# A small product of 49 groups moved from one stage of a graph network to another

## The diff under test

The edge product leaves the attention stage and becomes part of the steps of the second SAGE stage: one group per step. It now has one PSUM bank for the turned rows and one for the product (before two of each), two output buffers (before four), loads of one group (before eight groups), and an output tensor of its own. Two PSUM banks are added to the SAGE stage's four.

```diff
+    def load(self, sp):
+        def stage(g, h, b):
+            need(sp, self.turned, g - 1)
...
+                sp.dma_start(self.rows[b][:, :, :].rearrange("p j a -> p (j a)"),
+                             self.edge_attr[bass.ds(g * W, W), :].rearrange("(p j) a -> p (j a)", j=G)
+                             ).then_inc(self.row_in[b], 16)
...
+    def store(self, sp):
+        def stage(g, h, b):
+            sp.wait_ge(self.taken, g + 1)
+            sp.dma_start(self.k.edge_part[bass.ds(g * W, W), :].rearrange("(p j) d -> p (j d)", j=G),
+                         self.out[b][:, :]).then_inc(self.stored[b], 16)
...
+    def turn(self, pe):
...
+                pe.wait_ge(self.row_in[b], (h + 1) * 16)
+                rows = self.rows[b]
+            need(pe, self.copied, g)
+            for j in range(G):
+                last = self.nc.tensor.transpose(self.turn_bank[0:self.A, j * T:(j + 1) * T], rows[:, j, :],
+                                                self.k.ident[:, :])
+            last.then_inc(self.turned, 1)
...
+    def copy(self, act):
+        def stage(g, h, b):
+            need(act, self.multiplied, g - 1)
+            act.wait_ge(self.turned, g + 1)
+            self.nc.scalar.activation(self.turned_rows[b][:, :], self.turn_bank[0:self.A, :],
+                                      ACT.Copy).then_inc(self.copied, 1)
...
+    def product(self, pe):
+        def stage(g, h, b):
+            pe.wait_ge(self.copied, g + 1)
+            need(pe, self.taken, g)
+            multiply_rows(self.nc, self.bank, self.turned_rows[b], self.k.we[:, :], self.multiplied)
...
+    def take(self, act):
+        def stage(g, h, b):
+            if not (isinstance(h, int) and h <= 0):
+                act.wait_ge(self.stored[b], h * 16)
+            act.wait_ge(self.multiplied, g + 1)
+            self.nc.scalar.activation(self.out[b][:, :], self.bank[:, :], ACT.Copy).then_inc(self.taken, 1)
...
-                steps(sp, k.NG, LAG, lambda at: rounds(at, [(0, load), (3, load_x), (LAG, store)]))
+                steps(sp, k.NG, LAG, lambda at: rounds(at, [(0, load), (0, edges.load(sp)), (3, load_x), (4, edges.store(sp)), (LAG, store)]))
+                edges.finish(sp)
...
-                steps(pe, k.NG, LAG, lambda at: rounds(at, [(2, turn_s), (1, turn_d), (3, mul_a), (2, mul_b)]))
+                steps(pe, k.NG, LAG, lambda at: rounds(at, [
+                    (2, turn_s), (1, turn_d), (2, edges.product(pe)), (3, mul_a), (1, edges.turn(pe)), (2, mul_b)]))
...
-                    (5, lambda g, h, b: ln.root(act, k.eps[:, 0:1], g, b)), (2, copy_base), (1, copy_own), (3, relu),
+                    (5, lambda g, h, b: ln.root(act, k.eps[:, 0:1], g, b)), (2, edges.take(act)), (1, edges.copy(act)),
+                    (2, copy_base), (1, copy_own), (3, relu),
...
-                for guests in AHEAD[1:] + BESIDE:
-                    edges.on_pe(pe, guests)
+                for _ in range(4):
                     sc.pe_scan(pe)
                 for n in range(M // 4):
-                    edges.on_pe(pe, LAST)
                     pe.wait_ge(factors, n + 1)
...
-                edges.on_pe(pe, edges.groups + 1 - edges.pe_n)
```

## The computation

```python
x = _layernorm(x + sage_twice(x))                 # h[src], segment sum, Wl, Wr, relu, twice
x = _layernorm(x + gat(x, edge_type))             # attention: segment max, exp, segment sum
x = _layernorm(x + gcn(x))
e = (edge_feat @ We1 + be1) @ We2 + be2           # 25000 x 16 -> 25000 x 128
msg = jax.nn.relu(e + node_feat[src])
h = (1.0 + eps) * node_feat + segment_sum(msg, dst)
```

## Baseline

| what | value |
|---|---|
| time, median of three runs | 2690.64 us |
| profiled execution, its own time | 2693.2 us |
| span of its trace | 2691.5 us |
| PE / DVE / ACT / POOL busy | 81% / 76% / 68% / 61% |
| second SAGE stage, stretch 1040 to 1080 us | PE 26.63, DVE 35.37, ACT 27.50, POOL 31.66 us busy of 40; granted clock 0.96; DMA share 0.72 at 200 GB/s |
| edge product, first and last matmul start | 1437.1 and 1617.0 us |

### One profiled run, no edit

How to read it: one execution, slowest core, us unless ns; L and a number is a source line. 1 busy time by engine, 2 the same in 40 slices (tenths; PEclk the granted TensorE clock), 3 DMA queues, 4 the chain that set the end, 5 groups by cost and what they waited for, 6 DMA issues and landing times. The chain is left out here.

```text
span 2691.5 us, 61156 instructions
## 1 busy us (share of the span) xinstructions
PE 2170.9 (81%) x12396; PEld 1640.2 (61%) x12396; DVE 2034.2 (76%) x5246; ACT 1837.2 (68%) x6996; POOL 1639.9 (61%) x1703
## 2 busy tenths in 40 slices
PE   1599999999997666669998898979998888778882
PEld 0266666666665566545555577868887555556551
DVE  6789999999999688869996646858998334367672
ACT  0389999999999466655553434648988666667772
POOL 1177776676764777667770012348785777737776
PEclk9599999999999799979996558989999999989997
DMA  1067888888887577745552218987776788744441
GB/s 37 8 215 256 260 262 267 262 262 267 261 271 249 164 204 195 187 129 149 146 148 82 79 70 258 329 236 222 235 235 211 225 242 246 231 142 120 121 127 41
DMA packets 644426, 514.94 MB, mean 191 GB/s; under 512 B 87643, under 2 KB 528338, under 8 KB 644324
## 3 DMA queue, kind: packets, MB, share of 16 engines
q1 hardware_dynamic: 599986, 426.23, 50.9%
q0 software_dynamic: 43904, 87.26, 12.7%
q10 hardware_dynamic: 462, 0.60, 0.1%
HBM read 259.32 MB, written 256.90 MB: 192 GB/s over the span
## 5 line engine op out<-in xcount | busy, mean ns | idle before, releaser
L965 POOL DMA_INDIRECT dn_XD<-x,dn_ends x196 | 195.6, 998 | 157.1 <-DMA x_own<-dn_XD 107.6
L2214 POOL DMA_INDIRECT out<-gi_OUT,gi_now x196 | 232.6, 1187 | 95.9 <-issue 50.3
L965 POOL DMA_INDIRECT dn_XS<-x,dn_ends x196 | 204.8, 1045 | 99.4 <-DMA dn_ends<-ends_i 52.6
L840 POOL DMA_INDIRECT lg_XS<-tab,lg_src_now x196 | 203.7, 1039 | 85.2 <-issue 57.9
L1044 PE MATMUL dn_bank<-pair_mix,dn_YT 128*128 128x256 f32 x784 | 195.2, 392 | 55.4 <-DVE dn_YT L1149 55.4
L822 POOL DMA_INDIRECT gc_XS<-tab,gc_src_now x196 | 200.8, 1024 | 53.8 <-issue 45.7
L879 ACT ACTIVATE dn_sp_square<-dn_Y 128x128 f32<-128x128 f32 x784 | 230.4, 303 | 2.0 <-DVE dn_Y L1180 2.0
L822 POOL DMA_INDIRECT s_XS<-tab,s_src_now x196 | 191.2, 976 | 56.0 <-issue 44.0
L822 POOL DMA_INDIRECT ga_XS<-tab,ga_src_now x196 | 186.2, 950 | 61.9 <-issue 56.4
L1044 PEld LDWEIGHTS dn_bank<-pair_mix,dn_YT 128*128 128x128 f32 x784 | 140.9, 189 | 92.2 <-DVE dn_YT L1149 76.4
L1605 PE MATMUL ga_bank<-w_cat,ga_DFT 128*128 128x396 f32 x392 | 156.1, 522 | 5.0 <-DVE ga_Z L1684 4.5
(11 more groups left out here) (405 smaller groups left out, 7682.2 us busy)
## 6 DMA issues: line engine op xcount, KB each, us to landing
dn_X<-x SPq DMA_DIRECT2D x98, 256.0 KB
tab<-dn_X1R SPq DMA_DIRECT2D x98, 256.0 KB
tab<-dn_H1R SPq DMA_DIRECT2D x98, 256.0 KB
tab<-dn_X2R SPq DMA_DIRECT2D x98, 256.0 KB
tab<-dn_X3R SPq DMA_DIRECT2D x98, 256.0 KB
x_own<-dn_XD SPq DMA_DIRECT2D x98, 128.0 KB, 3.2
tab<-dn_HR SPq DMA_DIRECT2D x98, 128.0 KB, 3.5
s_XD<-tab SPq DMA_DIRECT2D x49, 256.0 KB
```

What stands on the lines that cost most here:

```text
L840: pool.indirect_dma_start(self.bufs[b][:, j * T:(j + 1) * T], None, self.table, bass.IndirectOffsetOnAxis(ap=self.now[b][:, j:j + 1], axis ...
L965: pool.indirect_dma_start(buf[b][:, j * T:(j + 1) * T], None, x, bass.IndirectOffsetOnAxis(ap=ends[b][:, j, which:which + 1], axis=0)).the ...
L2214: pool.indirect_dma_start(out, bass.IndirectOffsetOnAxis(ap=now[b][:, j:j + 1], axis=0), OUT[b][:, j * T:(j + 1) * T], None, bounds_check= ...
```

## On the chip

The kernel now needs 0.71% less time.

The changed kernel takes 2670.26 us (median of seven runs, 2659.28 to 2679.06), the kernel before 2688.48 us (seven runs, 2681.16 to 2691.88): ratio 0.9929, 95% interval 0.9904 to 0.9954, so 19 us faster. The traced execution of after has a span of 2657.5 us, 34.0 less than before; a second trace of the same kernel has 2676.3 us.

The account below looks back on a forecast made before the run. Guest edge work was taken to bound the attention, GpSimd's gathers the SAGE stage, with a nearly as long TensorE-ScalarE loop. Saving 68 us less 33 us lost gave 35 us faster, 2656 us; range 2635 to 2685.

Parts of the forecast that it names:

- The attention: Attention stage: VectorE's waits behind the guest edge work shrink, 68 us saved in all.
- the first wait: Attention: VectorE's 14.46 us wait for transposes that TensorE reaches behind nine guest groups; about 1 left, 13.5 us saved.
- the scans' hand-overs: Attention's four scans: 28 short copies wait 22.1 us for TensorE; 1.6 us left, 20.5 us saved.
- the wait at the end: After attention: VectorE stands 41.29 us until the next stage's first product; 7 us left, 34 us saved.
- The loop: SAGE stage, row product to row product through ScalarE and TensorE: 4.08 us grows to 5.6 us with the edge work.
- the mean period of 5.75 us: SAGE stage: each step takes 5.75 us, 0.68 us more over 49 groups, so 33 us lost.
- The term beyond the loop: SAGE step: longer landings of the queues' transfers and the two output buffers could add 0.1 to 0.4 us.
- The base: SAGE stage before the change: GpSimd's gathers set a period of 5.07 us.
- The strongest way to slower: SAGE stage: late store of two groups before delays ScalarE; 6.7 us a period, 80 us lost, 2703 us; slower 0.10.

## Looking back

### Why the prediction was right in direction and too high in size

**The main cause.** The kernel became about 19 us faster (2688.48 to 2670.26 us, ratio 0.9929) because the attention lost 68.8 us of waiting behind edge work (202.7 to 133.9 us), of which the second SAGE stage gave back 50.1 us (247.0 to 297.1 us over 47 steps). Most of that loss came from the place of the edge work in the step order: with it put at the end of the step on TensorE and ScalarE, the same work and the same bytes, the scans took 257.7 us and the kernel 2631.85 us. What the order on either engine alone is worth was not measured.

**The attention: right.** Forecast were 68 us: 13.5 us of the first wait, 20.5 us of the scans' hand-overs, 34 us of the wait at the end. Measured were 13.2 (14.46 to 1.23), 20.5 (22.1 to 1.6) and 34.8 us (41.29 to 6.46), together 68.5 us. VectorE carries the stage's chain, so its waits for an engine that is busy with other work could be read straight from its rows.

**The loop: right at the full clock.** The forecast named it: row product, two copies of ScalarE, turn, edge product, product, turn of the edge rows, row product; 5.6 us. With the edge store issued one step sooner, steps with 2.4 GHz granted took 5.60 us. In that kernel four transposes more in the loop made such a step 6.04 us, lengthened the scans from 290.0 to 319.6 us and took the ratio to the kernel before from 0.9904 to 0.9997; a ScalarE copy more left the step at 5.61 us where the clock was full. In the changed kernel itself such steps took 5.60 us and more: the one behind a wait of 2.03 us for the store took 6.29.

**The step that failed: the mean period of 5.75 us, so 33 us lost.** It measured 6.32 us, and the loss was 50.1 us. The term beyond the loop was given to late landings alone, 0.1 to 0.4 us. They did come: from 920 to 1160 us ScalarE waited 45.6 us in all for the store of two groups before. But with that wait taken away by a sooner store the scans took 290.0 us, only 7.1 us less, and the time did not change measurably (2664.67 us). The larger term was TensorE's clock, which the forecast took as full throughout. In the kernel with the sooner store a step took 5.60 us where the granted clock was 1.00, 7.49 us where it was 0.72, and 6.17 us in the mean. Per 47 steps that divides the 50.1 us into about 16 us for the loop at full clock ((5.60 - 5.26) x 47), 27 us for stretches with the lower clock ((6.17 - 5.60) x 47), and 7 us for the store. This is an account read from steps; no run held the clock at its full level. The kernel before had a mean clock of 0.93 from 924 to 1128 us too, but its loop of 4.08 us lay over a microsecond below its mean step of 5.26 us, so it had room for slower stretches of TensorE; what they cost it was not taken apart.

The base was read from one step too, 5.07 us, where the mean of the stage was 5.26 us; that made the forecast loss about 9 us larger, and so hid part of the clock's term. With its own period of 5.75 us and a base of 5.26 us the forecast loss would have been 24 us over 49 groups, not 33. That the two errors went against each other, and brought the time nearer, was luck.

**The strongest way to slower did not come.** A store of two groups before that lands late, and holds up ScalarE and all behind it, was to make a step 6.7 us and the kernel slower than before. The waits came, but a step with one of the longest took 6.29 us, and taking them all away won 7 us of scans.

**On reading bubbles.** The Trainium skill, in "Perfetto Trace Analysis", section "Optimization Strategy", says that a gap that repeats on the engine that should be saturated can mean too few buffers for the next tile. The changed kernel's trace has a repeated gap on ScalarE, which was not saturated (141.56 us busy of the 204 from 924 to 1128 us): its wait at the two output buffers, 45.6 us in all. A sooner store removed it and shortened the scans by 7.1 us; most of the time came back as ScalarE waiting for TensorE (36.4 and 30.5 us, in the changed kernel 8.7 and 19.0). Behind the gap stood a second loop, nearly as long, through TensorE.

**What stays open.** The time that the stage still loses with the edge work at the end of the step, 257.7 for 247.0 us, was not taken apart; a lower clock is not what is left, as its mean there was 0.97 and before the change 0.93 (924 to 1128 us). Nor is it settled what brings TensorE's clock down in the loop.

### What to carry to other kernels

Before guest work goes into a pipelined stage, add it to each loop from one step to the next, not to the engine's busy time: an engine with room in its total still has none in a loop that runs through it. Put guests where the engine would wait for another engine of the loop anyway, here behind the host's last product of the step, while ScalarE copies it; the order alone was worth 36 us (2668.02 to 2631.85 us, measured side by side). And price the loop at the lower clock as well when TensorE is on it and the trace shows the clock falling.

### What was not expected of the hardware

In the loop TensorE's granted clock fell to its lower level, 1.2 GHz, again and again although TensorE's longest wait for ScalarE there was 0.8 us (with the store one step sooner, 0.92 in the mean from 924 to 1128 us, 0.72 from 1056 to 1068 us). With the edge work at the end of the step the mean was 0.97, although single waits of TensorE, then for the gathered rows, were longer there, up to 2.3 us. The Trainium skill's page "TensorE: Matmul & The Clock Gate", section "What's actually happening", says that the slow clock is the resting state and that TensorE's activity lifts it; the traces show both levels, and that the clock fell although every single wait was short.

The late gather stage, which the change touches only through the address of one input, took 245.4 and 258.5 us in two traces of one kernel. A single pair of traces would have told of a gain of 34 us where there are about 20.
